# Queries and keys of a small vision transformer in three blocks of 128 features, and scores of four heads at a time in the two halves of the array rows

### Which function is being tuned?

```python
# 128 images, 16 patches each and a class token: 17 tokens; E = 192, 12 heads of 16
w = einsum('po,eco->ecp', pinv, proj_weight)                 # fold the patch weights
h = concat([cls_tok, patches(x) @ w + proj_bias], axis=1)
# attention
qkv = layernorm(h) @ w_qkv + b_qkv                           # 192 -> 3 * 192
scores = einsum('bhsd,bhtd->bhst', q, k) / sqrt(16)
ctx = einsum('bhst,bhtd->bhsd', softmax(scores), v)
h = h + ctx @ w_out + b_out
# feed forward, 192 -> 768 -> 192
h = h + gelu(layernorm(h) @ in_weight + in_bias) @ out_weight
```

### What does the change do?

Queries and keys are computed as three blocks of 128 features: one holds eight heads of the queries, one eight heads of the keys, and one the last four heads of both. ScalarE moves the mixed block out in four pieces of 64 partitions each into two new tiles, `qZ` and `kZ`, so that even and odd half-steps of images lie in the two halves of the partitions. The scores come four heads at a time (64 rows, 68 columns): 24 matmuls a step in place of 32, alternately in the upper and lower half of the array rows, and the two halves write to two neighbouring banks. These banks are the former `d_ps[2]`, `s_ps` and `v_ps[0]`, now one tensor `mid`, so some waits are new. The exponential is taken in two instructions, since the score columns lie in another order; the masks on VectorE work on 128 partitions and come in two parts. At the start the query and key columns of the weights are put in the new order by strided copies, and the biases are loaded in six pieces.

```diff
+HR = 64 // DK
+HSETS = HEADS // HR
...
+RK = HR * NT
+ZB = GB // 2
+ZT = ZB * NT
+ZW = ZT + 32 - NT + 1
+HALF = P // 2
...
+QKV_COLS = ((E, E + P, E - P), (2 * P, E, P))
...
-        qT = sb("qT", [EH, 2, 2, QW])
-        kT = sb("kT", [EH, 2, QT])
+        qT = sb("qT", [P, 2, QW])
+        qZ = sb("qZ", [P, 2, ZW])
+        kT = sb("kT", [P, QT])
+        kZ = sb("kZ", [P, ZT])
...
-        kbd = sb("kbd", [EH, 2, GB, HK])
+        kbd = sb("kbd", [P, GB, RK])
+        kbz = sb("kbz", [P, ZB, RK])
...
-        ssub = sb("ssub", [P, 2, HEADS * NT])
+        ssub = sb("ssub", [P, 2 * HSETS, RK])
...
-        d_ps = [pb("d0"), pb("d1"), pb("d2"), pb("d3")]
-        s_ps, a_ps = pb("s_ps"), pb("a_ps")
-        v_ps = [pb("v0"), pb("v1")]
+        first_s = sb("first_s", [P, 1])
+
+
+        mid = ctx.enter_context(nc.psum_tensor("mid", [P, 3, 512], F32))
+        d_ps = [pb("d0"), pb("d1"), mid[:, 0], pb("d3")]
+        s_ps, a_ps = mid[:, 1], pb("a_ps")
+        v_ps = [mid[:, 2], pb("v1")]
...
-        def half_bank(p, f, m):
-
-            bank = (s_ps, a_ps)[f] if p == 0 and m == 1 else qkv_bank(p, f)
-            return bank[:, 0:GT + CW] if p == 0 else bank[:, m * GT:(m + 1) * GT]
+        def qk_bank(p, blk):
+
+            n = GT + (CW if p == 0 else 0)
+            if blk == 1:
+                return a_ps[:, 0:n] if p == 0 else d_ps[2][:, GT:2 * GT]
+            return d_ps[3 if blk == 2 else 2][:, 0:n]
+
+        def score_banks(s):
+
+            first = 1 if s == 1 or (s % STEPS == 0 and s >= 2 * STEPS) else 0
+            return mid[:, first:first + 2]
...
-            def project(g, f):
+            def project(g, blks):
                 n = GT + (CW if g == 0 else 0)
-                for m in range(2):
-                    last = split_product(half_bank(g, f, m)[0:EH, :], wqkv_s,
-                                         slice(f * E + m * EH, f * E + (m + 1) * EH), xT1[:, :, 0:n])
+                for blk in blks:
+                    last = split_product(qk_bank(g, blk), wqkv_s, slice(blk * P, (blk + 1) * P), xT1[:, :, 0:n])
                 return last
 
             def scores(s):
                 g = s // STEPS
                 pe.wait_ge(dve_k, g + 1)
-                pe.wait_ge(act_qk, 2 * g + 2)
+                pe.wait_ge(act_qk, 3 * g + 3)
                 if s >= 1:
                     pe.wait_ge(dve_sub, s)
-                for tl in range(2):
+                if s == 1:
+                    pe.wait_ge(dve_h, TILES * 3 + 1)
+                if s % STEPS == 1 and g >= 2:
+                    pe.wait_ge(dve_out, TILES * (g - 2) + 1)
+                for piece in range(HSETS):
                     for j in range(4):
-                        b = (s % STEPS) * SB + tl * 4 + j
-                        for hf in range(2):
-                            last = mm(s_ps[32 * j:32 * j + 32, tl * 204 + hf * HK:tl * 204 + (hf + 1) * HK],
-                                      qT[:, g % 2, hf, b * NT:b * NT + 32], kbd[:, hf, b, :], True, True)
+                        for r in range(2):
+                            tl = (0, 1, r)[piece]
+                            b, z = (s % STEPS) * SB + tl * 4 + j, (s % STEPS) * 4 + j
+                            rows, at = slice(r * HALF, (r + 1) * HALF), ((1, 0), (2, 1), (0, 2))[piece][r] * RK
+                            q = qZ[rows, g % 2, z * NT:z * NT + 32] if piece == 2 else \
+                                qT[rows, g % 2, b * NT:b * NT + 32]
+                            k = kbz[rows, z, :] if piece == 2 else kbd[rows, b, :]
+                            last = mm(score_banks(s)[32 * j:32 * j + 32, r, at:at + RK], q, k, True, True)
...
-                    pe.wait_ge(act_qk, 2 - f)
+                    pe.wait_ge(act_qk, 3 - 2 * f)
+                if f == 0 and p == 1:
+                    pe.wait_ge(dve_sub, 1)
+                if f == 0 and p == G - 1:
+                    pe.wait_ge(dve_sub, STEPS * p)
                 if f < 2 and p >= 3:
                     pe.wait_ge(dve_out, TILES * (p - 2))
                 if f == 2 and p >= 2 and not v_early(p):
                     pe.wait_ge(dve_h2, TILES * (p - 1))
                 if f < 2:
-                    project(p, f).then_inc(pe_qk, 1)
+                    project(p, ((1, 0) if p else (0,), (2,) if p else (2, 1))[f]).then_inc(pe_qk, 1)
...
-                act.activation(pexp[:], ssub[:], ACT.Exp, scale=SCALE).then_inc(act_exp, 1)
+                act.activation(pexp[:].rearrange("p t (c k) -> p c t k", c=HSETS)[:, 0:2],
+                               ssub[:, 1:5, :].rearrange("p (c t) k -> p c t k", c=2), ACT.Exp, scale=SCALE)
+                act.activation(pexp[:].rearrange("p t (c k) -> p c t k", c=HSETS)[:, 2], ssub[:, 0:6:5, :], ACT.Exp,
+                               scale=SCALE).then_inc(act_exp, 1)
...
-            def with_bias(f, m, src, dst):
-                return act.activation(dst, src, ACT.Identity, bias=bqkv_s[:, 2 * f + m:2 * f + m + 1])
-
-            def images(f, r, m):
-                return (qT[:, r, m, 0:QT], kT[:, m, :])[f].rearrange("p (b t) -> p b t", t=NT)
+            def images(t, n):
+                return t[:, 0:n * NT].rearrange("p (b t) -> p b t", t=NT)
+
+            def with_bias(dst, src, rows, blk):
+                return act.activation(dst, src, ACT.Identity, bias=bqk_s[rows, blk:blk + 1])
+
+            def whole(g, blk, dst):
+
+                return with_bias(images(dst, GB)[:, :, 0:NP],
+                                 qk_bank(g, blk)[:, 0:GT].rearrange("p (b t) -> p b t", t=NP), slice(0, P), blk)
+
+            def tail_images(dst, n):
+
+                return dst[:, :, 0:n * NT].rearrange("p r (b t) -> p r b t", t=NT)[:, :, :, NP]
+
+            def cls_columns(src, r, n):
+                return src[:, GT:GT + r * GB].rearrange("p (r b) -> p r b", r=r)[:, :, 0:n]
+
+            def set_z(g):
+
+                bank = qk_bank(g, 1)
+                for f, dst in ((1, kZ[:]), (0, qZ[:, g % 2])):
+                    frm = slice(f * HALF, (f + 1) * HALF)
+                    for tl in range(2):
+                        to = slice(tl * HALF, (tl + 1) * HALF)
+                        src = bank[frm, 0:GT].rearrange("p (s a j t) -> p s a j t", s=STEPS, a=2, t=NP)[:, :, tl]
+                        last = with_bias(dst[to, 0:ZT].rearrange("p (s j t) -> p s j t", s=STEPS, t=NT)[:, :, :, 0:NP],
+                                         src, frm, 1)
+                        if g == 0:
+                            if f:
+                                cols = kZ[to, :].rearrange("p (r b t) -> p r b t", r=1, t=NT)[:, :, :, NP]
+                            else:
+                                cols = tail_images(qZ[to], ZB)
+                            last = with_bias(cols, cls_columns(bank[frm], 2 - f, ZB), frm, 1)
+                last.then_inc(act_qk, 1)
 
             def qk_out(g, f):
                 act.wait_ge(pe_qk, 2 * g + (1 if f == 1 else 2))
-                if f == 0 and g >= 2:
+                if f == 1:
+                    if g >= 1:
+                        act.wait_ge(dve_k, g)
+                    last = whole(g, 2, kT)
+                    if g == 0:
+                        last = with_bias(kT[:].rearrange("p (r b t) -> p r b t", r=1, t=NT)[:, :, :, NP],
+                                         cls_columns(qk_bank(g, 2), 1, GB), slice(0, P), 2)
+                    last.then_inc(act_qk, 1)
+                if g >= 2 and f == 0:
                     act.wait_ge(pe_s, STEPS * (g - 1))
-                if f == 1 and g >= 1:
-                    act.wait_ge(dve_k, g)
-                for m in range(2):
-                    bank = half_bank(g, f, m)[0:EH, :]
-                    last = with_bias(f, m, bank[:, 0:GT].rearrange("p (b t) -> p b t", t=NP),
-                                     images(f, g % 2, m)[:, :, 0:NP])
+                if f == (1 if g == 0 else 0):
+                    set_z(g)
+                if f == 0:
+                    last = whole(g, 0, qT[:, g % 2])
                     if g == 0:
-
-                        for r in range(2 if f == 0 else 1):
-                            last = with_bias(f, m, bank[:, GT:GT + GB], images(f, r, m)[:, :, NP])
-                last.then_inc(act_qk, 1)
+                        last = with_bias(tail_images(qT, GB), cls_columns(qk_bank(g, 0), 2, GB), slice(0, P), 0)
+                    last.then_inc(act_qk, 1)
 
             def high(xT, bank, cols):
...
-            act.activation(wqkv_s[:, 0:2], wqkv_raw[:], ACT.Copy).then_inc(act_w, 1)
+            act.activation(wqkv_s[:, 0:2].rearrange("p c (f e) -> p c f e", e=E)[:, :, 0:3:2],
+                           wqkv_raw[:].rearrange("p c (f e) -> p c f e", e=E)[:, :, 0:3:2], ACT.Copy)
+            for to, at, n in QKV_COLS:
+                ins = act.activation(wqkv_s[:, 0:2, to:to + n], wqkv_raw[:, :, at:at + n], ACT.Copy)
+            ins.then_inc(act_w, 1)
...
-                sc = s_ps[:, 0:2 * HEADS * NT].rearrange("p (h k) -> p h k", k=NT)
```

(32 more changed lines are left out.)

### What did one profiled run look like?

The page is one execution under the profiler, slowest core; times in us unless marked ns, Lnnn a source line. Parts: engine busy times, 40 slices in busy tenths (PEclk is TensorE's granted clock), DMA queues, the critical chain, the costliest instruction groups (busy, mean ns, idle before and its releaser), DMA issues.

```text
span 218.2 us, 5668 instructions
## 1 busy us (share of the span) xinstructions
PE 206.3 (95%) x2267; PEld 188.6 (86%) x2267; DVE 150.9 (69%) x397; ACT 105.7 (48%) x236; POOL 35.0 (16%) x42
## 2 busy tenths in 40 slices
PE   6999899998889899999999999999999998889994
PEld 3777899896779799999999999999999887779894
DVE  1002677987898786878687869786967778666634
ACT  2002034342547913991299128912893695466470
POOL 9000369330030010201020103010301000011000
PEclk9999999999999999999999999999999999999999
DMA  6998761542422532511210131012200130010011
GB/s 169 356 366 264 243 229 58 179 58 38 90 92 44 110 116 29 92 79 64 34 16 0 49 48 17 5 38 51 24 3 36 39 31 8 0 41 0 0 41 54
DMA packets 35546, 17.52 MB, mean 80 GB/s; under 512 B 27840, under 2 KB 32832, under 8 KB 35520
## 3 DMA queue, kind: packets, MB, share of 16 engines
q1 hardware_dynamic: 34464, 14.77, 26.4%
q10 hardware_dynamic: 1056, 2.38, 3.3%
HBM read 13.88 MB, written 3.27 MB: 79 GB/s over the span
## 4 chain that ended last, share of the span: by engine, by line
PE 76%; DVE 11%; ACT 6%; issue 3%; DMA 2%; POOL 1%; SPq 0%; ACTq 0%; DVEq 0%
PE d L271 43%; PE v L271 11%; PE a_ps L271 7%; PE s_ps L271 7%; PE a_ps L368 2%; ACT pinv_s L685 2%; PE a_ps L345 2%; DMA pinv_s<-pinvt 2%; DVE wt_s L850 1%; DVE st L808 1%; ACT gl_hi L689 1%; PE v L302 1%; DVE xT L826 1%; PE v L303 1%; DVE h L984 1%
## 5 line engine op out<-in xcount | busy, mean ns | idle before, releaser
L1064 POOL TENSOR_TENSOR rstd<-ve,mhalf 128x2 f32<-128x2 f32 (+1 forms) x18 | 13.6, 757 | 165.6 <-DVE ve L812 165.6
L271 PE MATMUL d<-xT,win_s 128*128 128x256 f32 x230 | 29.6, 284 | 1.3 <-DVE wt_s L927 0.8
L919 DVE TENSOR_TENSOR gl_lo<-pinv_s,gl_hi 128x512 fp32r<-128x512 f32 (+1 forms) x26 | 17.6, 681 | 17.8 <-ACT gl_hi L689 17.8
L271 PEld LDWEIGHTS d<-xT,win_s 128*128 128x128 f32 x230 | 27.7, 188 | 2.6 <-issue 1.0
L271 PE MATMUL d<-wf,x_s 128*128 128x192 f32 x156 | 28.0, 331 | 0.6 <-DVE wf L880 0.6
L271 PEld LDWEIGHTS d<-wf,x_s 128*128 128x128 f32 x156 | 25.0, 190 | 1.8 <-DVE wf L880 1.0
L632 ACT ACTIVATE pexp<-ssub 128x408 f32<-128x408 f32 x16 | 8.7, 544 | 34.7 <-DVE ssub L834 34.7
L271 PE MATMUL d<-w_s,gl_hi 128*128 128x384 f32 x90 | 21.2, 351 | 0.7 <-ACT gl_hi L689 0.7
L271 PE MATMUL d<-xT,wqkv_s 128*96 128x256 f32 (+1 forms) x150 | 21.6, 289 | 0.0
L860 DVE TENSOR_SCALAR kbd<-kT,mask_s 96x544 f32<-96x544 f32 x48 | 21.0, 506 | 0.0
L685 ACT ACTIVATE pinv_s<-d,bin_s 128x256 f32<-128x256 f32 x46 | 19.1, 465 | 2.5 <-PE d L271 2.2
(11 more groups left out here) (124 smaller groups left out, 380.2 us busy)
## 6 DMA issues: line engine op xcount, KB each, us to landing
x_s<-xt SPq DMA_DIRECT2D x6, 768.0 KB, 6.6
wt_s<-wt SPq DMA_DIRECT2D x8, 288.0 KB, 4.8
x_s<-xt ACTq DMA_DIRECT2D x2, 768.0 KB, 5.1
v_dram<-wt_s SPq DMA_DIRECT2D x8, 192.0 KB, 2.0
vbd<-v_dram SPq DMA_DIRECT2D x96, 16.0 KB, 2.0
out_p<-wt_s SPq DMA_DIRECT2D x8, 192.0 KB, 2.2
pinv_s<-pinvt SPq DMA_DIRECT2D x8, 128.0 KB, 5.3
wqkv_raw<-w ACTq DMA_DIRECT2D x1, 576.0 KB, 3.8
```

The source lines that it names most:

```text
L271: return pe.matmul(out, lhsT, rhs, start=start, stop=stop)
L919: dve.tensor_tensor(gl[1][:, at, cols], gl_raw[:, n % 2, 0:k * w].rearrange("p (c n) -> p c n", c=k), gl[0][:, at, cols].bitcast(F32), ALU ...
L1064: pool.tensor_tensor(rstd[:, ln, at:at + n], ve[:, ln, at:at + n], mhalf[:, 0:n], ALU.pow).then_inc(pool_rstd, 1)
```

### What were the times without the change?

| what | value |
|---|---|
| median of three runs | 220.16 us |
| profiled execution, its own time | 220.01 us |
| its span in the profile | 218.2 us |
| TensorE matmul busy | 206.3 us (95%) |
| TensorE weight loads busy | 188.6 us (86%) |
| VectorE busy | 150.9 us (69%) |
| ScalarE busy | 105.7 us (48%) |
| GpSimd busy | 35.0 us (16%) |
| granted TensorE clock | full (9 in every slice of 40) |
| chain that ended last | TensorE 76%, VectorE 11%, ScalarE 6%, issue 3%, DMA 2% |

### What was predicted before the run?

TensorE was taken to set the pace in the steady groups: six of eight groups at 0.65 us give 3.9 us, less 0.5 us in head and last group, a net gain of about 3.4 us: 216.7 us, range 213.0 to 219.6.

### Faster or slower?

The kernel now needs 2.1% more time.

The changed kernel took 224.44 us (median of four runs, 223.49 to 226.08), against 220.17 us before on the same chip: a ratio of 1.0209 with a 95% interval of 1.0175 to 1.0243. It is slower, by about 4.3 us.

A forecast was written before the change was run, and what follows sets the result against it.

The forecast's parts named there:

- the longer evacuation: Query evacuation on ScalarE: 0.83 us for two pieces becomes about 1.8 us for one whole block and four half-height pieces.
- the room for this work: On ScalarE, after the exponential and before the first transposes at 144.00: about 1.9 us, so the added work fits narrowly.
- The prediction's way to the slower side: Longer ScalarE run pushes the exponential past the transposes in every group, 1 us each against 0.65 gained: 222.5 us; slower 0.12.
- what the prediction had named as a chance only: Scores on TensorE: if the two row halves overlap in time, scores may drop to half, some 2.5 us more gained.
- Query and key products: On TensorE, 20 products become 15, 1.87 us against 2.34: 0.47 us saved, part of it turning into a wait.
- the forecast of this wait: Second transposes wait for ScalarE's copy of the class context, ending at 130.62: about 0.25 us of the saving is lost.
- What TensorE gains in all: Scores and query and key products together, less the wait at the second transposes: net about 0.65 us a group.
- the term of the scores: Score matmuls on TensorE, 32 to 24 a step at 27.5 ns each: 0.22 us saved, twice a group, 0.44 us.
- a loss of 0.5 us in the head and the last group: Head and last group wait on ScalarE and VectorE; extra evacuation and exponentials there may cost 0.5 us.

### Why was the prediction wrong?

The forecast was 216.7 us, from 220.16, with a chance of 0.12 for slower; measured were 224.44 us.

**The main cause.** ScalarE moves the mixed block of queries and keys out of its bank in four pieces of 64 partitions, 363 ns each, where two pieces of 466 ns did all the queries. Together with the query block (473 ns) this holds ScalarE for 2.0 us in place of 0.8, right in front of the table load and the GELUs of the same iteration. The second feed-forward product on TensorE needs the last third of the GELUs' result, and its weight load now waits 1.07 us in every steady group. With three of the four pieces left out, and all else of the change kept, the period of the groups fell from 22.62 to 21.49 us, below the 22.05 us of before, and the kernel took 219.42 us, a ratio of 0.9938 to before. Three copies of the same shape added to the kernel before at that place raised its period to 22.68 us and its time to 223.39 us; put where ScalarE is idle they cost nothing (219.88 us).

**The step that failed.** The prediction saw the longer evacuation and sized it well ("about 1.8 us", measured 1.93 us of work). What it had wrong is the next step, the room for this work: it asked of only one consumer, the exponential and the transposes that wait for it, and found 1.9 us. Between the evacuation and that exponential ScalarE runs the GELUs, whose consumer comes earlier on TensorE. In the kernel before that one had about 0.3 us of slack: three copies added in front of the GELUs moved these by 0.85 us, and the product waited 0.58 us. The exponential was indeed in time: in the changed kernel it ends 1.3 us before its transposes begin (145.74 and 147.06 us). The prediction's way to the slower side had the right engine and nearly the right cost (1 us a group), and the wrong wait: it put the collision at the exponential, and gave it too small a chance.

**What TensorE saves: nearly right in sum, by a wrong count.** The prediction took 32 score matmuls a step and let them become 24, and so does the description of the change ahead of it. That is a misreading: the code has 8 images x 2 halves = 16 before and 8 x 3 = 24 after. Each of these float32 matmuls leaves two records in the trace, 32 before and 48 after. The number of instructions rose by half, and the cost is not one per instruction. That the scores still got shorter is due to what the prediction had named as a chance only, that the two halves of the array rows work at the same time, and to the shorter rows of 68 columns in place of 102. The single records show both. Before, they start in fours, as many as there are strips, 87 ns apart (137.83 to 137.87 us, then from 137.92); after, they start in eights, 59 ns apart (140.28 to 140.33, then from 140.34). Twice as many run together, and the time of such a set went down by a third, as the columns did. The fence is the changed kernel's timeline of one step of scores.

```profile
140.20 0.47 PE L290 MATMUL mid<-kbd,qT 64*32 64x68 f32 x32
...
140.47 0.47 PE L290 MATMUL mid<-kbz,qZ 64*32 64x68 f32 x16
...
140.87 0.33 PE L321 MATMUL v<-id_s,xn 128*128 128x128 f32 x1
```

48 records take 140.87 - 140.20 = 0.67 us, 14 ns each, where 32 took 0.88 us (27.5 ns each) or, in the other step, 0.75 us. That is 0.29 us saved a group, and not the 0.44 us forecast, and not the half either: the first 32 take 0.27 us, the last 16 (`kbz`, with the step to the next product) 0.40 us, and why these are slower was not settled. The Trainium skill, page "TensorEngine Tiling (Array Packing)", section Key Properties, says that different tiles of the array can load weights and multiply in parallel; the sets of eight, 59 ns apart, agree with it.

**Query and key products: right in size.** Twenty products became fifteen; the key block shrank from 1.17 us to about 0.6 us, and as forecast a part of it turned into a wait of the second transposes for ScalarE's copy of the class context (forecast 0.25 us, measured 0.32 us). That the forecast of this wait came near is luck: by its own times the shorter product ends 0.55 us before 131.21, at 130.66, and the copy at 130.62, which leaves hardly a wait. What TensorE gains in all was forecast at 0.65 us a group, and with three of the four pieces of the evacuation left out it shows: 22.05 - 21.49 = 0.56 us. That the sum comes so near is in part luck, since the term of the scores rested on a wrong count. It counts in four groups at the steady period (from 77.7 to 165.9 us before), where the forecast took six. What was missed is the other term, 22.62 - 21.49 = 1.13 us a group for the evacuation.

**The ends.** Forecast was a loss of 0.5 us in the head and the last group. At full clock the head is even: in a run of the changed kernel with the exponential in one instruction, the transposes behind the first second-layer product start 0.02 us later than before (77.88 against 77.86 us). The last two groups lose 1.3 us (53.6 against 52.3 us from the last steady group's transposes to the end). With three of the four pieces left out they lose 0.5 us, and with all four pieces and the exponential in one instruction 1.1 us. By these single runs 0.8 us of the 1.3 is the evacuation again and 0.2 us the second exponential; the rest was not settled. In these groups, too, the chain of the changed kernel has the end of the evacuation, with the copy of the transposed probabilities and the table load behind it, ahead of the GELU:

```profile
178.52 0.48 ACT qT L690
179.00 0.48 ACT pT L674
179.50 1.28 ACT L757
180.79 0.85 ACT pinv_s L757 x2
```

**The granted clock.** About 0.9 us of the 4.3 us between the medians belongs to two of the four runs of the changed kernel, which show a lower mean clock. In the profiled one the granted clock of 52 to 54 and 54 to 56 us is 0.60 and 0.55, mostly the lower of its two levels, 1.2 GHz in place of 2.4, after TensorE had stood idle for 1.00 us ahead of the first value products at 50.32 us and for 0.69 us ahead of the next at 52.45 us. A run with the exponential in one instruction stood idle 1.2 us at the first of these places and kept the full clock, so the idle time alone does not decide; why some runs have it and others not was not settled. The runs at full clock are still 3.3 and 3.5 us slower than before (223.49 and 223.64 us), and that is the evacuation: with three of its four pieces left out, a run at full clock took 217.66 us.

### What carries over to other kernels?

When a change lengthens the work of an engine in a fixed order, the room is not that of one consumer but the smallest among all the later results of that engine until it next stands idle; go down its program from the added work and compare each result with the moment at which it is wanted. An engine that is busy half the time can have 0.3 us of slack at one place and take 1 us more at another for nothing, so the place of added work counts for more than its amount. And count instructions in the code before dividing a group of the trace by its number of records.

### What did the runs show of the hardware that was not expected?

Moving 64 partitions x 128 elements out of a bank takes ScalarE 363 ns, and 128 partitions x 256 elements 473 ns: four times the elements for 30% more. Cutting an evacuation into quarters therefore costs three times as much, 1.45 us against 0.47.

A float32 matmul leaves two matmul records in the trace and a weight load beside each (16 score matmuls, 32 records); one with float32r operands leaves one (five for the five of a projection block), and so does a float32 transpose.

The switch of ScalarE's table takes 1.28 us, and in these traces it does not wait for its function's input. Before the change it began at 133.71 us, when the product that the GELU reads had just begun (133.62), and ended at 134.99, 0.04 us ahead of the GELU; in the last group it ended at 191.89 us and the GELU, waiting for TensorE, began at 193.75. In the changed kernel the product begins at 136.03 us and the load only at 137.35, and the whole load stands on the chain. The Trainium skill, page "ScalarE: Activation LUTs", section "What ACT_TABLE_LOAD costs", gives 1,283 ns for the load, as measured here, and a drain of about 1.38 us besides; the changed kernel's trace has no such time on either side of the load (query evacuation to 137.33, load 137.35 to 138.63, GELU at 138.64 us), so the drain is not borne out.
